# All experts' weights resident in SBUF in the two routed expert stages, a block's weights addressed by a TensorE register

## The edit

The rings of weight buffers are replaced by one tensor for all experts' gate and up weights and one for all down weights. SyncE issues their loads at the start of the stage, behind the routing constants and the shared expert's weights, and its loop now only stores outputs and fetches rows. TensorE waits for all weights once, ahead of the first block. It reads the owners of 16 blocks at a time from DRAM into its registers, five times in f0 and three times in f3, and each matmul of gate_up and of project has a register in the address of its weights.

```diff
--- before.py
+++ after.py
@@ -734,7 +734,8 @@
     W_GU, W_D, S_IN, S_OUT = (d[f"{tag}_{m}"] for m in ("gate_up", "down", "shared_in", "shared_out"))
     FT = S_IN.shape[0]
     NS = NBLK * FT
-    XD, WD, YD, GD, XTD = 10, 8, 4, len(G.got_here), 3
+    LOT = 16
+    XD, YD, GD, XTD = 10, 4, len(G.got_here), 3
     slots, results = G.slots[0:NB * P, :], G.results[0:NB * P, :]
     owner_row = nc.dram_tensor(f"{tag}_owners", (1, P), I32, kind="Internal").ap()
     with Stage(nc, tag, G.owed) as st:
@@ -756,7 +757,7 @@
         s_in, s_out = ring("s_in", [P, 4, P], FT), ring("s_out", [P, D], FT)
         s_act, s_hid = ring("s_act", [P, BLK], 2), ring("s_hid", [P, BLK], 2)
         xb, xbT = ring("xb", [P, D], XD), ring("xbT", [P, KC, P], XTD)
-        w_gu, w_d = ring("w_gu", [P, KC, 2 * F], WD), ring("w_d", [FR, 2, D], WD)
+        w_gu, w_d = st.sb("w_gu", [P, E, KC, 2 * F]), st.sb("w_d", [FR, E, 2, D])
         act_g, hid, hidT = ring("act_g", [P, F], 2), ring("hid", [P, F], 2), ring("hidT", [FH, 2, P], 2)
         yb, got = ring("yb", [P, D], YD), ring("got", [P, K, D], GD)
 
@@ -780,7 +781,8 @@
         (x_turned, xT_kept, gu_made, g_done, hidden, h_turned, hT_kept, y_made, y_kept, combined) = (
             st.sem(m) for m in ("x_turned", "xT_kept", "gu_made", "g_done", "hidden", "h_turned", "hT_kept", "y_made", "y_kept",
                                 "combined"))
-        x_here, w_here, y_sent = ([st.sem(f"{m}{u}") for u in range(deep)] for m, deep in (("x_here", XD), ("w_here", WD), ("y_sent", YD)))
+        x_here, y_sent = ([st.sem(f"{m}{u}") for u in range(deep)] for m, deep in (("x_here", XD), ("y_sent", YD)))
+        w_here = st.sem("w_here")
         sent, got_here = G.sent, G.got_here
         all_sent, got_base = G.n_sent + TILES * K * 16, list(G.n_got)
         group_stats, eps = st.sb("group_stats", [P, TPB, 6]), st.sb("eps", [P, 1])
@@ -795,14 +797,6 @@
         with nc.Block() as block:
             @block.sync
             def _(sp):
-                def fetch_w(i):
-                    u = i % WD
-                    if i >= WD:
-                        sp.wait_ge(y_made, i - WD + 1)
-                    e = sp.value_load(owner_row[0:1, i:i + 1], min_val=0, max_val=E - 1)
-                    sp.dma_start(w_gu[u][:, :, :], W_GU[bass.ds(e, 1), :, :, :].rearrange("o p k f -> p (o k) f")).then_inc(w_here[u], 16)
-                    sp.dma_start(w_d[u][:, :, :], W_D[bass.ds(e, 1), :, :, :].rearrange("o p k f -> p (o k) f")).then_inc(w_here[u], 16)
-
                 def fetch_x(i):
                     u = i % XD
                     if i >= XD:
@@ -822,11 +816,12 @@
                 for j in range(FT):
                     sp.dma_start(s_in[j][:, :, :], S_IN[j]).then_inc(shared_here, 16)
                     sp.dma_start(s_out[j][:, :], S_OUT[j]).then_inc(shared_here, 16)
+                for e in range(E):
+                    sp.dma_start(w_gu[:, e, :, :], W_GU[e]).then_inc(w_here, 16)
+                    sp.dma_start(w_d[:, e, :, :], W_D[e]).then_inc(w_here, 16)
                 sp.wait_ge(owners_made, 1)
                 sp.dma_start(owner_row.rearrange("o p -> p o"), owner_int[:, :]).then_inc(owners_kept, 16)
                 sp.wait_ge(owners_kept, 16)
-                for i in range(WD):
-                    fetch_w(i)
                 sp.wait_ge(sent, all_sent)
                 for i in range(XD):
                     fetch_x(i)
@@ -834,8 +829,6 @@
                     store_y(i)
                     if i + XD < NB:
                         fetch_x(i + XD)
-                    if i + WD < NB:
-                        fetch_w(i + WD)
                 for b in range(EARLY if out is not None else 0):
                     sp.wait_ge(normed, b + 1)
                     sp.dma_start(out[:, of(b), :], G.x_tok[:, of(b), :]).then_inc(out_sent, 16)
@@ -920,12 +913,19 @@
                     last.then_inc(x_turned, 1)
 
                 def gate_up(i):
-                    pe.wait_ge(w_here[i % WD], (i // WD + 1) * 32)
+                    if i == 0:
+                        pe.wait_ge(w_here, E * 32)
+                        pe.wait_ge(owners_kept, 16)
+                    if i % LOT == 0:
+                        lot = nc.values_load_multi_w_load_instructions(owner_row[0:1, i:i + LOT], engines=(mybir.EngineType.PE,),
+                                                                       min_val=0, max_val=E - 1,
+                                                                       skip_runtime_bounds_check_because="owners are clamped to E - 1")[1]
+                        expert.update(zip(range(i, i + LOT), lot))
                     pe.wait_ge(xT_kept, i + 1)
                     if i >= 2:
                         pe.wait_ge(hidden, i - 1)
                     for k in range(KC):
-                        last = pe.matmul(pgu[i % 2], xbT[i % XTD][:, k, :], w_gu[i % WD][:, k, :], start=(k == 0), stop=(k == KC - 1))
+                        last = pe.matmul(pgu[i % 2], xbT[i % XTD][:, k, :], w_gu[:, bass.ds(expert[i], 1), k, :].rearrange("p o f -> p (o f)"), start=(k == 0), stop=(k == KC - 1))
                     last.then_inc(gu_made, 1)
 
                 def turn_h(i):
@@ -943,7 +943,7 @@
                     if i >= 2:
                         pe.wait_ge(y_kept, i - 1)
                     for k in range(2):
-                        last = pe.matmul(pyb[i % 2], hidT[i % 2][:, k, :], w_d[i % WD][0:FH, k, :], start=(k == 0), stop=(k == 1))
+                        last = pe.matmul(pyb[i % 2], hidT[i % 2][:, k, :], w_d[0:FH, bass.ds(expert[i], 1), k, :].rearrange("p o f -> p (o f)"), start=(k == 0), stop=(k == 1))
                     last.then_inc(y_made, 1)
 
                 def turn_group(b):
@@ -956,6 +956,7 @@
                             last = pe.transpose(room[:, c, t * P:(t + 1) * P], G.x_tok[:, b * TPB + t, c * P:(c + 1) * P], G.ident[:, :])
                     last.then_inc(turned_x, 1)
 
+                expert = {}
                 score()
                 up(0)
                 up(1)
```

## What the kernel has to compute

```python
y = shared(x)
for e in chosen(x):
    g, u = split(x @ W_gate_up[e])      # 256 x 352
    y += w[e] * ((silu(g) * u) @ W_down[e])   # 176 x 256
x = layernorm(x + y)
```

## The kernel as it stood

| what | value |
|---|---|
| time, median of 3 runs | 5215.46 us (5206.03 to 5220.06) |
| time of the profiled execution | 5213.35 us |
| its span | 5211.5 us |
| PE busy over the span | 4526.8 us (87%) |
| DVE busy | 3111.8 us (60%) |
| ACT busy | 1996.1 us (38%) |
| mean DMA rate over the span | 69 GB/s |
| gate_up weights, of DRAM into SBUF | x118, 352.0 KB each |
| down weights | x118, 192.0 KB each |
| rows in, and outputs back | x118 each, 128.0 KB each |

### Profiler output for the unedited kernel

How to read it: one execution, slowest core, us unless ns; L and a number is a source line. 1 busy time by engine, 2 the same in 40 slices (tenths; PEclk the granted TensorE clock), 3 DMA queues, 4 the chain that set the end, 5 groups by cost and what they waited for, 6 DMA issues and landing times. The chain is left out here.

```text
span 5211.5 us, 88436 instructions
## 1 busy us (share of the span) xinstructions
PE 4526.8 (87%) x34984; PEld 2994.9 (57%) x34984; DVE 3111.8 (60%) x5929; ACT 1996.1 (38%) x2816; POOL 1045.8 (20%) x1438
## 2 busy tenths in 40 slices
PE   7438836799999999998988999996999999799894
PEld 4225523466666666666555777774555555545463
DVE  7872346788888888874433666666222224756533
ACT  3311214556556565653223555553111110334411
POOL 2324040634435335332100000000000000200022
PEclk7559977899999999998789999996999999789997
DMA  2306851222121121210100000000344442000046
GB/s 63 112 18 193 262 158 43 55 55 55 48 63 47 48 65 44 60 44 18 53 26 20 17 12 11 19 1 16 114 127 128 127 126 70 31 22 26 10 152 185
DMA packets 403839, 357.55 MB, mean 69 GB/s; under 512 B 241791, under 2 KB 305668, under 8 KB 402374
## 3 DMA queue, kind: packets, MB, share of 16 engines
q1 hardware_dynamic: 394214, 326.71, 21.7%
q0 software_dynamic: 9216, 25.18, 1.6%
HBM read 278.59 MB, written 68.82 MB: 67 GB/s over the span
## 5 line engine op out<-in xcount | busy, mean ns | idle before, releaser
L3460 DVE SCALAR_TENSOR_TENSOR g_y<-a_f,a_cw,g_y 128x504 f32<-128x504 f32 x714 | 490.1, 728 | 211.3 <-ACT g_y L3321 206.1
L3623 PE MATMUL a_f<-g_xT,a_w 128*128 128x512 f32 x952 | 448.3, 615 | 23.5 <-DVE g_y L3460 18.4
L662 DVE TENSOR_TENSOR f_act_g<-f_act_g,f_pu 128x512 f32<-128x512 f32 x132 | 90.7, 687 | 497.6 <-ACT f_act_g L615 497.6
L3623 PEld LDWEIGHTS a_f<-g_xT,a_w 128*128 128x128 f32 x952 | 181.1, 196 | 235.8 <-issue 226.5
L615 ACT ACTIVATE f_act_g<-f_pg 128x512 f32<-128x512 f32 x132 | 78.7, 597 | 589.7 <-PE f_pu L563 589.6
L3298 POOL TENSOR_TENSOR a_Xd<-a_Xd,a_T 128x31 f32<-128x31 f32 (+15 forms) x496 | 289.9, 585 | 38.9
L3296 POOL TENSOR_TENSOR a_T<-a_Xd,a_Nd 128x31 f32<-128x31 f32 (+15 forms) x496 | 270.2, 545 | 39.0
L563 PE MATMUL f_pg<-g_xT,f_w_in 128*128 128x512 f32 x528 | 253.2, 603 | 12.9 <-DMA f_w_in<-in_f_in_w 7.6
L580 PE MATMUL f_py<-f_w_out,f_hidden 128*128 128x256 f32 x1056 | 249.0, 379 | 0.4 <-DVE f_hidden L669 0.4
L563 PE MATMUL f_pu<-g_xT,f_w_in 128*128 128x512 f32 x528 | 249.1, 594 | 0.0
L580 PEld LDWEIGHTS f_py<-f_w_out,f_hidden 128*128 128x128 f32 x1056 | 200.6, 190 | 82.6 <-issue 62.0
(11 more groups left out here) (570 smaller groups left out, 10003.5 us busy)
## 6 DMA issues: line engine op xcount, KB each, us to landing
f_w_gu<-in_f_gate_up SPq DMA_DIRECT2D x118, 352.0 KB, 3.4
f_w_in<-in_f_in_w SPq DMA_DIRECT2D x132, 256.0 KB, 2.8
f_scale<-f_comb SPq DMA_DIRECT2D x256, 128.0 KB, 3.3
f_w_d<-in_f_down SPq DMA_DIRECT2D x118, 192.0 KB, 3.9
f_w_out<-in_f_out_w SPq DMA_DIRECT2D x132, 128.0 KB, 2.9
a_c_row<-c_rows SPq DMA_DIRECT2D x128, 128.0 KB, 3.1
f_xb<-slots SPq DMA_DIRECT2D x118, 128.0 KB, 3.4
results<-f_yb SPq DMA_DIRECT2D x118, 128.0 KB, 3.5
```

What stands on the lines that cost most here:

```text
L3460: last = dve.scalar_tensor_tensor(out, v3(front(n, j)[:, :], SEQ)[:, :, 0:SEQ - back_by], cw[(n // NBLK) % 2][:, j, TAPS - 1 - back_by:TAP ...
L3623: last = pe.matmul(front(n, j)[:, :], w[u][:, c, j * P:(j + 1) * P], G.xT[:, c, (n % NBLK) * BLK:(n % NBLK + 1) * BLK], start=(c == 0), st ...
```

## Forecast, written ahead of the run

The prediction took TensorE to bound the block loops, with a transfer limit close behind. Idle time of 39 us, less 10 for owner reads and 6 for address arithmetic, gave 23 us gained: 5192 us, range 5170 to 5240.

## Measured

Change in run time: -0.94%.

The changed kernel takes 5164.24 us (median; 5162.48 to 5166.60), beside 5213.93 us of the kernel before: a ratio of 0.9906 with a 95% interval of 0.9889 to 0.9923, or 50 us less.

What follows compares the result with a forecast made beforehand.

Steps and rivals of the forecast that it cites:

- a transfer limit close behind: In the two block loops, DMA engines 0.82 and 0.77 busy, next to TensorE busy 213.03 of 240.00 and 100.23 of 112.00 us.
- TensorE's wait for weights: In the first loop, 22.4 of PE's 27 us idle was waiting for a block's weights; it should vanish.
- 0.94 us for a read between two issues: SyncE's time between issuing fetches of rows and weights, used to price each TensorE owner read at 1.2 us.
- 27 us and 12 us, 39 in all, at most: PE's idle time in the first and last block loops, taken as the most the change could gain.
- 10 us for eight reads of owners: Cost on TensorE's instruction stream of reading owners from DRAM eight times, counted at 1.2 us each.
- 6 us of address arithmetic exposed: In 118 blocks, the part of TensorE's register address work not hidden behind queued matmuls, 6 us.
- The fear that it would be exposed, 85 us: Rival: TensorE's address work in 118 blocks isn't hidden, costing 85 us, 56 us slower at 5271 us; chance of slower 0.22.
- 39 - 16 = 23 us: Forecast gain over both loops: 39 us of PE idle time less 10 us for reads and 6 us for addresses.
- That 8.7 MB would be in SBUF long before the first block: First stage's 16 experts load in some 35 us, over 100 us ahead of the loop, so no wait before its first block.

## Review

### Why the direction was right and the gain was twice the forecast

**The main cause of the 50 us.** The block loops were bound by SyncE's serial loop: one read of an owner from DRAM into a register and four DMA issues a block. That loop took 3.16 us a block in the mean of 480 to 660 us, and 2.88 us with half of the weights left out, while TensorE does a block in 2.49 us when nothing holds it up. In the first loop SyncE waited for other engines only 17.1 of 240 us, and its fetches were only two blocks ahead in a ring of 8 weight buffers. The change takes the read and two of the four issues out of it. The number that shows it: with nothing changed but the reads, 16 owners at a time in place of one, and all weights still fetched for each block, the kernel took 5160.4 us, a ratio of 0.9916 (0.9888 to 0.9944), against 0.9906 (0.9889 to 0.9923) of the whole change, and the loops were 40.5 us shorter, against 46.7 us. The other way round, with the weights resident but a read and two tiny fetches a block put back on SyncE, the two loops were 26.3 us longer than after the change, which had saved 46.7 us there. The traffic has a part too: it made the reads longer (the gap that holds one is 1.24 us against 0.97 us with half of the weights left out) and, once the issue is quick, is a limit of its own close by: with the reads in lots the DMA engines were full at 304 GB/s and the loops 13.2 us longer than with half the weights as well. The two parts overlap, and no run says how much of the 50 us is each one's: the lots alone saved 40.5 us in the loops, half of the weights alone 27.9 us, both together 53.7 us.

**What bounds the loops: half right.** The prediction said TensorE, with a transfer limit close behind. TensorE's wait for weights was real, 22.4 us, and it went. But it came from fetches issued late, not mainly from slow transfers, and SyncE was not named as a limit, though the rows that the prediction used for another purpose, 0.94 us for a read between two issues, were a piece of its loop of 3.16 us.

**The step that failed: "27 us and 12 us, 39 in all, at most".** The prediction took PE's busy time as the shortest that the loops could be, and what is left of their length as all that could be gained. With nothing in TensorE's way (all weights resident, experts fixed when the kernel is built) the loops took 299.8 of 352.5 us, so 52.7 us were to be had, and 13.7 us of the miss is here. The busy time of PE is not its shortest time: in the first loop it was 213.03 us before and 200.75 us after, for the same matmuls at the same clock. The four matmul instructions of a block's gate_up start 0.30 us apart where nothing holds them up (1.35 us for the four, the last one 0.46 us) and are shown as 0.46 us each. So a pause below 0.16 us is shown as busy, and a longer one is shown short by as much. A page of the Trainium skill, "Perfetto Trace Analysis", section "Tensor Engine Instruction (MATMUL, LD_WEIGHTS)", says that the end of a matmul is estimated and not observed; this trace agrees, with instructions that start 0.30 us apart and are shown as 0.46 us. The wait of the weight loads for the same semaphore, 33.8 us, stood beside the 22.4 us that the prediction used, and is what the first loop gained, 33.9 us; that they agree so closely may be chance. The kernel before showed the better floor itself, in the blocks that the full ring fed: from the 3rd to the 17th block of the first loop the starts of gate_up lie 2.49 us apart, and from there on 3.11 us in the mean.

```profile
500.21 1.35 PE L928 MATMUL f_pb<-f_w_gu,f_xbT 128*128 128x352 f32 x4
...
502.70 1.35 PE L928 MATMUL f_pb<-f_w_gu,f_xbT 128*128 128x352 f32 x4
...
505.19 1.35 PE L928 MATMUL f_pb<-f_w_gu,f_xbT 128*128 128x352 f32 x4
...
508.17 1.45 PE L928 MATMUL f_pb<-f_w_gu,f_xbT 128*128 128x352 f32 x4 [0.33 <-DMA f_w_d<-in_f_down]
```

118 blocks at 2.49 us are 294 us, so of 352.5 us of loops 59 us were waits and the ends of the loops, and not 39.

**The costs on TensorE: twice too high.** The prediction took 10 us for eight reads of owners and left 6 us of address arithmetic exposed. In the loops both together measured 6.0 us (305.8 us against 299.8 us with the experts fixed), which is 1.0 us for each of the six reads that lie there; the first read of the first stage cost 2.0 us more ahead of its loop, and that of the last stage nothing. That is 8 us of the 16. The arithmetic was free, the blocks following one another at 2.49 us with and without it. The fear that it would be exposed, 85 us, was not borne out at all.

**The sum.** 39 - 16 = 23 us was forecast; 52.7 - 6.0 = 46.7 us came in the loops: 13.7 us more from what was there to be had and 10 us more from the costs. Of the 48.4 us by which the profiled execution got shorter, 1.7 us came outside the loops, within what the rest of the program varies by (the stretch between the loops alone differed by 22 us between two of the runs).

**The first loads.** That 8.7 MB would be in SBUF long before the first block was right: by the trace the last of them landed at 392.6 us, 73 us ahead of the first gate_up, which started at 465.4 us (465.6 us before). The first transposes of rows even began 2.1 us earlier than before, and the first read of owners took 2.0 us of that back.

### What to carry to other kernels

An engine that issues DMAs is a serial worker too: add up its issues, its reads of registers and the gaps between them for one round of the loop, and compare that with the round of the engine that computes. Suspect it of being the limit when it hardly ever waits for a semaphore and its fetches are not as far ahead as the ring is deep. Reading 16 owners at once, a change of a few lines, gave nearly as much here as keeping 8.7 MB of weights in SBUF: 40.5 against 46.7 us in the loops. And take an engine's shortest round from a stretch in which it did not wait (here the first blocks of the loop, 2.49 us apart in the kernel before too), not from its busy time.

### What the runs showed of the hardware

- The gap between SyncE's issues that holds the read of one owner from DRAM into a register, with the address arithmetic behind it (0.18 us where there is no read), took 0.97 us in the mean at 189 GB/s of traffic and 1.24 us at 261 GB/s. With 16 owners in one go the gap took 2.0 to 2.2 us at 304 GB/s, and such a read held up TensorE's blocks by 0.83 to 0.99 us within the loops and the first block of the first stage by 2.0 us. The Trainium skill, "DMA: Bandwidth & Descriptors", section "Latency and other measured facts", gives a floor of about 600 ns for `tensor_load`. If that is this read, the runs agree with it as a floor: the shortest gap, 0.93 us, less 0.18 us is 0.75 us.
- The time between the issues does not show as an issue. In SyncE's timeline of the kernel before the four issues of one round (548.27 to 551.07 us) fill 1.55 of 2.80 us, so it looks half idle when it is not. The Trainium skill, "Perfetto Trace Analysis", section "What "DMA-bound" means", would see such a limit as a track that is solid with DMA slices; here the track had gaps and the limit was there all the same.
- TensorE took a register in the address of each matmul's moving operand at no visible cost: 459 and 378 ns in the median as before, and 2.49 us a block.
